# Normed outputs of the last three chunks added in the next group; fourth channel tile a step sooner; output product copied ahead of the silus

## The edit

Three things change the order of work; nothing changes in what is computed. In unit 0 of each group the tile `H` 3 and its convolution go from step 6 to step 5, and the two gate tiles of step 5 go to step 6. On ACT the copy of `p_out` to `half`, which stood at the end of a step, behind the second tile's drain and the silus, stands right behind the copy `g_hi` (`high_gated`), in all steps but step 1 of unit 0. On DVE `add_normed` of chunks 5, 6 and 7 goes from step 7 of unit 1 and steps 0 and 1 of the next group to steps 5, 6 and 7 of unit 0 of the next group; the last group keeps the old order for its own sums.

```diff
 WORK = [
     [[("G1", 0, (1,)), ("G1", 1, (1,))], [("G1", 2, (1,)), ("G1", 3, (1,))], [("H", 0, (0, 1))], [("H", 1, (0, 1))],
-     [("H", 2, (0, 1))], [("G0", 0, (0,)), ("G0", 1, (0,))], [("H", 3, (0, 1))], [("G0", 2, (0,)), ("G0", 3, (0,))]],
+     [("H", 2, (0, 1))], [("H", 3, (0, 1))], [("G0", 0, (0,)), ("G0", 1, (0,))], [("G0", 2, (0,)), ("G0", 3, (0,))]],
...
+            def save_half(g, c):
+
+                act.wait_ge(out_ready, step(g, 0, c) + 1)
+                wait(act, out_added, 8 * g - 7 + c)
+                nc.scalar.activation(half[:, c, :], p_out[:], ACT.Copy).then_inc(half_saved, 1)
...
                         if not late:
                             high_gated(s)
 
+                        if e == 0 and c > 1:
+                            save_half(g, c - 1)
+                        elif e == 1 and c == 0:
+                            save_half(g, 7)
                         if c == 0 and (g, e) != (0, 0):
                             wo_split_hi(g, e, (0, 1))
...
                         if late:
                             high_gated(s)
-                        if (e == 0 and c > 0) or (e == 1 and c == 0):
-                            pc = c - 1 if e == 0 else 7
-                            act.wait_ge(out_ready, step(g, 0, pc) + 1)
-                            wait(act, out_added, 8 * g - 7 + pc)
-                            nc.scalar.activation(half[:, pc, :], p_out[:], ACT.Copy).then_inc(half_saved, 1)
+                        if e == 0 and c == 1:
+                            save_half(g, 0)
...
-                        if e == 1 and c > 1:
+                        ffn_step = last and e == 1
+                        if e == 1 and c > 1 and (c < 7 or last):
                             add_normed(g, c - 2)
-                        elif e == 0 and c < 2 and not (g == 0):
-                            add_normed(g - 1, 6 + c)
-                        ffn_step = last and e == 1
+                        elif e == 0 and c >= 5 and not (g == 0):
+                            add_normed(g - 1, c)
```

## What the kernel has to compute

```python
proj = x @ in_proj_w.T                         # gate 8192 | hBC 8192+1024+1024 | dt 128
hBC  = silu(causal_conv4(hBC) + conv_b)        # hs, B, C: 128 heads of 64, 8 groups of 128
dt   = clip(softplus(dt + dt_bias), 0, 100);  A = -exp(A_log)
Y    = chunked_scan(hs * dt, dt * A, B, C)     # chunks of 128 tokens, a carried state a head
g    = (Y + hs * D) * silu(gate)
g    = g * rsqrt(mean(g * g over each group's 1024 channels) + 1e-5) * norm_w
x    = layernorm(x + g @ out_proj_w.T)
out  = layernorm(x + x @ W.T + bias + sum_n 2 * lora_weights[n] * (x @ lora_A[n].T) @ lora_B[n].T)
```

## Where the time went without the edit

| what | value |
|---|---|
| time, median of 3 runs | 1634.86 us (1634.72 to 1638.07) |
| profiled execution, its own time | 1637.78 us |
| profiled execution, span | 1636.0 us |
| granted PE clock, mean | 0.995 |
| busy: PE | 1587.1 us, 97% |
| busy: DVE | 1354.4 us, 83% |
| busy: ACT | 1219.2 us, 75% |
| busy: POOL | 1234.4 us, 75% |
| DMA queue with most of the traffic | 175.72 MB, 33.3% of 16 engines' span |

### Profiler output for the unedited kernel

The page is one execution under the profiler, slowest core; times in us unless marked ns, Lnnn a source line. Parts: engine busy times, 40 slices in busy tenths (PEclk is TensorE's granted clock), DMA queues, the critical chain, the costliest instruction groups (busy, mean ns, idle before and its releaser), DMA issues.

```text
span 1636.0 us, 27330 instructions
## 1 busy us (share of the span) xinstructions
PE 1587.1 (97%) x9088; PEld 1300.3 (79%) x9088; DVE 1354.4 (83%) x1885; ACT 1219.2 (75%) x2362; POOL 1234.4 (75%) x1020
## 2 busy tenths in 40 slices
PE   7999999999999999999999999999999999999987
PEld 6788888888878888788888888888887888878754
DVE  5786898869988798877988689886998879887786
ACT  5877777876867877787787777788677778778742
POOL 3577788687797868778787778968688886877772
PEclk9999999999999999999999999999999999999999
DMA  3632324233242323434233232433333332342311
GB/s 121 239 124 90 120 88 149 82 110 110 97 146 82 110 97 106 137 97 115 83 119 124 87 116 99 135 100 101 111 103 127 103 102 84 114 136 97 123 39 46
DMA packets 87148, 178.69 MB, mean 109 GB/s; under 512 B 16480, under 2 KB 20576, under 8 KB 86624
## 3 DMA queue, kind: packets, MB, share of 16 engines
q1 hardware_dynamic: 83760, 175.72, 33.3%
q10 hardware_dynamic: 3248, 1.22, 0.3%
HBM read 172.17 MB, written 4.72 MB: 108 GB/s over the span
## 4 chain that ended last, share of the span: by engine, by line
PE 72%; POOL 10%; issue 7%; ACT 6%; DVE 4%; DMA 0%; SPq 0%; POOLq 0%; DVEq 0%
PE proj L504 13%; PE proj L506 13%; PE proj L505 13%; PE p_out L552 5%; PE p_out L554 5%; PE p_out L553 5%; PE p_yd L662 5%; PE p_st L645 4%; PE p_hid L516 3%; ACT decay L801 2%; POOL w_lo L976 2%; POOL y L1076 2%; POOL xd L994 2%; ACT decay L813 2%; POOL dh L1034 1%
## 5 line engine op out<-in xcount | busy, mean ns | idle before, releaser
L504 PE MATMUL proj<-x_hi,w_hi 128*128 128x512 f32 x1160 | 461.5, 398 | 10.2 <-DVE x_lo L1254 7.6
L505 PE MATMUL proj<-x_lo,w_hi 128*128 128x512 f32 x1160 | 452.7, 390 | 0.0
L506 PE MATMUL proj<-x_hi,w_lo 128*128 128x512 f32 x1160 | 452.6, 390 | 0.0
L976 POOL TENSOR_TENSOR w_lo<-raw,w_hi 128x512 fp32r<-128x512 f32 x209 | 284.7, 1367 | 102.2 <-ACT w_hi L720 101.0
L1129 DVE SCALAR_TENSOR_TENSOR hs<-proj,uch,hs 128x511 f32<-128x511 f32 (+2 forms) x384 | 285.5, 744 | 49.5 <-ACT hs L747 43.7
L801 ACT ACTIVATE decay<-decay,tok 128x128 f32<-128x128 f32 x1024 | 312.7, 392 | 0.0
L1034 POOL TENSOR_TENSOR dh<-dh,eac 128x512 f32<-128x512 f32 x96 | 131.5, 1369 | 187.4 <-DVE eac L1189 187.4
L504 PEld LDWEIGHTS proj<-x_hi,w_hi 128*128 128x128 f32 x1160 | 218.8, 189 | 53.6 <-issue 6.8
L506 PEld LDWEIGHTS proj<-x_hi,w_lo 128*128 128x128 f32 x1160 | 218.3, 188 | 46.1
L505 PEld LDWEIGHTS proj<-x_lo,w_hi 128*128 128x128 f32 x1160 | 218.8, 189 | 42.3
L1158 DVE TENSOR_TENSOR decay<-decay,cb 128x1024 f32<-128x1024 f32 x128 | 189.3, 1479 | 55.6 <-ACT decay L813 52.6
(11 more groups left out here) (124 smaller groups left out, 3037.0 us busy)
## 6 DMA issues: line engine op xcount, KB each, us to landing
decay<-acum_d SPq DMA_DIRECT2D x128, 512.0 KB, 4.1
raw<-w_t SPq DMA_DIRECT2D x209, 256.0 KB, 2.8
eac<-eacum_d SPq DMA_DIRECT2D x192, 128.0 KB, 3.0
wo_raw<-wo_t SPq DMA_DIRECT2D x32, 256.0 KB, 3.9
c_new<-wo_t SPq DMA_DIRECT2D x32, 256.0 KB, 3.7
hs<-x_t SPq DMA_DIRECT2D x8, 256.0 KB, 5.7
acc<-x_tok SPq DMA_DIRECT2D x1, 2048.0 KB, 9.0
out<-acc SPq DMA_DIRECT2D x8, 256.0 KB, 2.0
```

The lines of the kernel that those rows point to most:

```text
L504: nc.tensor.matmul(dst[:], w_hi[:, ws, k, :], x_hi[:, k, cols], start=(k == 0), stop=False)
L505: nc.tensor.matmul(dst[:], w_hi[:, ws, k, :], x_lo[:, k, cols], start=False, stop=False)
L506: mm = nc.tensor.matmul(dst[:], w_lo[:, ws, k, :], x_hi[:, k, cols], start=False, stop=(k == KC - 1))
L976: nc.gpsimd.tensor_tensor(w_lo[:, s].rearrange("p a b -> p (a b)"), raw[:, s, :], w_hi[:, s].rearrange("p a b -> p (a b)").bitcast(F32), A ...
```

## Forecast, written ahead of the run

The prediction took PE to bound the kernel and summed 4.6 + 7 - 1 = 10.6 us less than 1634.86, so 1624.3 us. It predicted 1624.5 us, with a range of 1619.5 to 1632.5 us.

## On the chip

Change in run time: -0.2%.

| | before | changed |
|---|---|---|
| median, us | 1637.25 (20 runs) | 1633.44 (20 runs) |
| lowest to highest, us | 1634.72 to 1638.67 | 1631.81 to 1637.45 |
| profiled execution, own time, us | 1637.78 | 1633.40 |
| profiled execution, span, us | 1636.0 | 1631.5 |
| granted PE clock in it | 0.995 | 0.995 |

The ratio is 0.998, with a 95% interval of 0.9973 to 0.9987: the kernel became 2 to 4 us faster.

A forecast was written before the change was run, and what follows sets the result against it.

The forecast's parts named there:

- TensorE bounds the kernel, and only its idle time can be won: Whole kernel: PE is busy 97% of the span and no product is removed, so only its idle time can go.
- The copy to half and the sooner channel tile win 4.6 us: Step 7 of unit 0: moving the copy ahead and H 3 a step sooner ends two PE waits, 3.0 + 1.6 us.
- the wait for hs: Step 7 of unit 0: transposes into p_hid wait for the last silu of H 3; 1.6 us over the span to win.
- nobody awaits what the earlier copy delays: ACT, unit 0: the earlier copy delays gate drains and silus by about 0.5 us, claimed to hold nothing up.
- Taking the adds out of steps 7, 0 and 1 wins 7 us: Step 1 of the next group: without DVE's 1.53 us add_normed in step 0, PE's waits shrink by 7 us.
- the wait called "issue": Step 1 of the next group: first output product waits for the last wo_lo split, 9.1 us over 8 groups; about 5 won.
- var: A little before step 1's first output product: PE waits for var, 2.4 us, of which 2 us would be won.
- Six taps and an add in one step cost about 1 us: Steps 5 to 7 of unit 0: DVE's added work, six convolution taps and an add_normed in step 5, costs about 1 us.
- The strongest way to end slower: Step 6: four channel tiles and the add make DVE's decay product late, over 1 us a group beyond gains; about 1642 us.

## Afterwards

### Why the prediction was wrong

The main cause: the added sum of chunk 5 stands on VectorE ahead of the eac product (the instruction that reads the PSUM bank `p_st` and so frees it), and in the new tile order TensorE needs this bank right then. This is a wait of TensorE in seven of eight groups that was not there before, recorded as 1.23 us and worth 1.47 us each. With that one instruction moved behind the eac product and all else as changed, the kernel took 1622.29 us, a ratio of 0.9916 to the kernel before on the same chip; with it ahead, 1633.44 us and a ratio of 0.998, on another chip. So of about 14 us won the change gave some 10 back.

Point by point:

- **TensorE bounds the kernel, and only its idle time can be won.** Right. The gains and losses of every run are waits of TensorE that went or came, and the length of a group moved with them: 193.38 us before, 191.60 us at best.
- **The copy to half and the sooner channel tile win 4.6 us.** Right in sum: with the adds in their old place the new order with the early copy is 5.3 us faster than before (1630.82 against 1636.15). But the term was read as two separate waits that end by two separate moves, 3.0 us for the copy and 1.6 us for hs. They are one stretch of ScalarE. The copy moved alone gave 1636.73 us against 1636.15, nothing, because the silus behind it ended 0.5 us later and the wait for hs grew from 1.6 to 5.4 us over the span. That nobody awaits what the earlier copy delays, as the prediction also said, is true only once the channel tile comes a step sooner and takes the silus out of that stretch.
- **Taking the adds out of steps 7, 0 and 1 wins 7 us, 5 from the wait called "issue" and 2 from var.** Right in sum by luck, wrong in both parts. From adds in their old place to adds in the new one with chunk 5 out of the way, a group gets 1.01 us shorter, 7 us over seven groups (the medians differ by 8.5). The wait called "issue", for the last wo_lo split (a low part of the output weights that VectorE computes), hardly moved, 9.1 to 8.6 us where 5 were to go: the split comes sooner, but so does TensorE, whose earlier wait for var is gone. And var cost more than the 2.4 us read: seven waits of it stood in the row of the matmuls, fourteen with 6.0 us in that of the weight loads.
- **Six taps and an add in one step cost about 1 us, since steps 3 and 4 of unit 1 hold as much and TensorE does not wait in them.** This step failed; the cost was some 10 us. The comparison counted VectorE's work and not the time that TensorE leaves for it. After step 3 of unit 1 there is no eac product at all, as chunk 4 begins a sequence. After step 4 there is one, and it ended only 0.43 us ahead of its use, so the step that was to show room showed that there was almost none. Moreover the new order puts a gate tile of 12 matmuls, not a channel tile of 24, ahead of the scan products of step 6, and 24, not 12, ahead of those of step 5. From the p_yd product of step 5 TensorE got to the p_st product of step 6 in 16.1 us before; in the new order with the add out of the way it is 10.7 us. VectorE's eac product, without the add ahead of it, ended 10.4 to 10.5 us after that p_yd product's start in either order; with the add it was 12.0 us. The slack, the time from the eac product's end to TensorE's use of the bank, went from 5.6 us to 0.25 by the tile order alone, and the add went on top. With the old tile order and the add in the same place the slack was 4.8 us and TensorE did not wait there: it takes both.
- **The strongest way to end slower: VectorE late by four channel tiles and the add.** The stretch was the right one, but it named the decay product of step 6, which PE did not wait for; it was the bank p_st, which VectorE frees some instructions later in the same step. Its price, over 1 us a group beyond all that was won and so 1642 us, was set too high: it took some 10 of about 14 us.

The rows of the weight loads of the kernel before and after show the two waits that were under-read. Before:

```profile
PEld p_hid L516 <- issue: 23.7, 127, 0.4
...
PEld p_out L552 <- issue: 17.2, 17, 2.8
...
PEld p_misc L527 <- issue: 6.0, 14, 0.6
...
PEld p_st L672 <- issue: 4.7, 2, 3.0
```

After the change:

```profile
PEld p_hid L516 <- issue: 21.8, 127, 0.2
...
PEld p_st L672 <- issue: 14.5, 9, 3.1
PEld p_out L552 <- issue: 12.0, 9, 2.6
```

The row of p_misc (var) is gone, 6.0 us; that of p_out is 5.2 us less (eight waits fewer, as many as there were for the copy), that of p_hid 1.9 us less, and that of p_st is 9.8 us more. That is 13.1 us won and 9.8 us lost, 3.3 us in all, and the medians differ by 3.8; the same waits in the matmuls' rows, 7.5 us won and 8.7 us lost, would make it a loss. And the step that was taken for proof of room, step 4 of unit 1 in the kernel before, VectorE's eac product and then TensorE's use of the bank:

```profile
613.89 0.68 DVE L1189 TENSOR_TENSOR eac<-p_st,eac 128x512 f32<-128x512 f32 x1
```

```profile
615.00 0.47 PE L672 MATMUL p_st<-xd_hi,b_hi 128*128 128x512 f32 x1
```

### What to carry to other kernels

When work is moved into a step, room on the engine is not the measure: list what that engine still has to deliver in the step, and take the time between each delivery's end and its use, in the new order of the engine that uses it. Here a reorder of the bounding engine's tiles changed such a slack by the whole length of the tiles moved (5.4 us from two moves of 12 matmuls), before anything was added. What nobody awaits, like a sum into an accumulator, goes behind the deliveries; that one line was worth 10 us here, more than the whole change. And two waits close together behind one engine are priced together, not each by its row.

### What the runs showed of the hardware

The same add, 128x512 in float32, took 0.74 us at its shortest and 1.81 us at its longest in one kernel. Where it took 1.81 us it began at 715.84 and GpSimd was at work on an operation of its own that it had begun 0.03 us earlier:

```profile
715.81 1.30 POOL L1005 TENSOR_TENSOR xd_lo<-xd,xd_hi 128x512 fp32r<-128x512 f32 x1
```

Moved behind the eac product it began in a gap of GpSimd (the operation named had ended at 713.01, the next began at 714.31) and took 0.74 us at 714.08. So an estimate of the time behind GpSimd is 1.07 of the 1.81 us. With the old tile order and the add in its new place the add took 1.52 us at 711.82 and ended 0.55 us after a GpSimd operation that was under way. The other way round, GpSimd's next operation beside the moved add took longer, 1.67 us against 1.29 us for the same one in the changed kernel:

```profile
714.31 1.67 POOL L1041 TENSOR_TENSOR dh<-dh,eac 128x512 f32<-128x512 f32 x1 [1.30 <-DVE eac L1196]
```

In the changed kernel:

```profile
719.98 1.29 POOL L1041 TENSOR_TENSOR dh<-dh,eac 128x512 f32<-128x512 f32 x1 [2.87 <-DVE eac L1196]
```

This bears on the main cause. An add of 0.74 us ahead of the eac product would have overrun the slack of 0.25 us by at most 0.5 us a group, by an estimate from these figures, and not by 1.47 us: the order on VectorE made the wait, and the meeting with GpSimd most of its length. The Trainium skill, "SBUF — State Buffer", section "SBUF: two separate sides", states that a VectorE operation with two inputs in SBUF and a GpSimd operation that reads SBUF exclude each other for a whole instruction. The trace agrees in the main, since the add reads half and acc from SBUF, and whichever of the two began second took longer. By the rule in full the add would have ended its own 0.74 us after GpSimd's operation; it ended 0.54 us after, and why is open. No run here took the GpSimd operation away, so that this was the reason is read from the traces and not tested.

The recorded idle time of the matmuls understated a wait: 1.23 us recorded, 1.47 us of a group's length. The idle time is counted from the modelled end of the matmul ahead, and where nothing is awaited the next one starts before that end: with the add behind the eac product the p_st product of step 6 began at 714.41, 0.25 us ahead of the modelled end of its forerunner.

```profile
714.27 0.39 PE L527 MATMUL p_misc<-cT,bT 128*128 128x128 f32 x2
```

The rows of the weight loads come closer: that of p_st grew by 9.8 us, 1.4 us for each of the seven groups.
